# Four dense stages of a graph network: whole-row maps, index rows through the scalar bank, paired roots, products shared among three engines

## The edit

Maps: H keeps the layout of X, so four ScalarE operations of 160 columns stand where six were, and d2 stores H in one transfer. The scalar halves get into psS by four matmuls with the identity, each writing one half of the partitions, instead of two transposes. d0: the index rows are no longer loaded broadcast; a float copy of the index column (VectorE) is spread on a diagonal (GpSimd) and multiplied by ones into free columns of psS, and ScalarE's copy takes them along. d2: ScalarE takes the roots, for two groups at a time, in place of the Newton steps. d2 and d3: VectorE copies HvT out. d3: ScalarE computes the first product A1, VectorE adds the second to it, GpSimd adds XT. Some lags move by one.

```diff
-            MAP = STATS + 2
-            TURN, MUL, STORE = MAP + 1, MAP + 2, MAP + 3
+            MAP = STATS + (3 if kind == 2 else 2)
+            TURN, MUL, STORE = MAP + 1, MAP + 2, MAP + (4 if kind == 0 else 3)
...
+                def pair(t):
+
+                    if t and t.slot % 2 == 1:
+                        return [Tile(t.n - 1, t.slot - 1, t.turn, P), t]
+                    return [t] if t and isinstance(t.n, int) and t.n == groups - 1 else []
...
 # sync
-                                rows = rows_of(h2, t).rearrange("p (k q) c -> p k q c", k=2)
-                                sp.dma_start(rows[:, :, 0, S:D], H[0:n, b, :, 0:96]).then_inc(stored[b], 16)
-                                sp.dma_start(rows[:, :, 0, 0:S], H[0:n, b, :, 96:D]).then_inc(stored[b], 16)
-                                sp.dma_start(rows[:, :, 1, :], H[0:n, b, :, D:2 * D]).then_inc(stored[b], 16)
+                                sp.dma_start(rows_of(h2, t), H[0:n, b, :, :]).then_inc(stored[b], 16)
...
-                            for a in range(2):
-                                sp.dma_start(row[0:n, b, a, 0:n], idx2T[a:a + 1, bass.ds(t.n * P, n)].broadcast_to([n, n]))\
-                                  .then_inc(index_in[b], 16)
...
 # scalar
-                            for p in range(2):
-                                norm.map(t, H[0:n, b, p, 0:96], src[0:n, b, 2 * p, S:D], 2 * p)
-                                norm.map(t, H[0:n, b, p, 96:D], src[0:n, b, 2 * p, 0:S], 2 * p)
-                                ins = norm.map(t, H[0:n, b, p, D:2 * D], src[0:n, b, 2 * p + 1, :], 2 * p + 1)
+                            for q in range(G):
+                                ins = norm.map(t, H[0:n, b, q, :], src[0:n, b, q, :], q)
                             ins.then_inc(norm.done, 1)
-                        t = tile(STATS + 1)
-                        if t and not newton:
-                            norm.root(act, t)
+                        if kind != 2:
+                            t = tile(STATS + 1)
+                            if t:
+                                norm.root(act, t)
...
-                            nc.scalar.copy(HvT[:, b, 0:G * t.rows], psV[0:96, b, 0:G * t.rows]).then_inc(v_out, 1)
-                            nc.scalar.copy(HsT[:, b, 0:2 * t.rows], psS[:, b, 0:2 * t.rows]).then_inc(s_out, 1)
+                            if kind < 2:
+                                nc.scalar.copy(HvT[:, b, 0:G * t.rows], psV[0:96, b, 0:G * t.rows]).then_inc(v_out, 1)
+                            if kind == 0:
...
+                                    nc.scalar.copy(HsT[:, b, :], psS[:, b, :]).then_inc(s_out, 1)
...
+                            else:
+                                nc.scalar.copy(HsT[:, b, 0:2 * t.rows], psS[:, b, 0:2 * t.rows]).then_inc(s_out, 1)
+                        t = tile(MUL) if kind == 3 else None
+                        if t:
+                            n, b = t.rows, t.slot
...
+                            for p in range(2):
+                                if positive(2 * t.n + p + 1):
+                                    act.wait_ge(product, 2 * t.n + p + 1)
+                                for q in (2 * p, 2 * p + 1):
+                                    ins = nc.scalar.activation(A1[0:n, b % 2, q, :], psO[0:n, q, 0:D], ACT.Copy, scale=NA[0:n, b, q, 0:1])
+                                ins.then_inc(part_a, 1)
+                        for t in pair(tile(STATS + 1)) if kind == 2 else []:
+                            norm.root(act, t)
...
 # tensor
-                            for p in range(2):
-                                tr = nc.tensor.transpose(psS[:, b % 2, p * n:(p + 1) * n], H[0:n, b, p, 96:224], ident[0:n, 0:n])
+                            for q in range(G):
+                                half, p = slice(S * (q % 2), S * (q % 2) + S), q // 2
+                                tr = nc.tensor.matmul(psS[half, b % 2, p * n:(p + 1) * n], H[0:n, b, q, 0:S], ident[0:n, 0:n], start=True, stop=True)
+                            if kind == 0:
+                                pe.wait_ge(ix["spread"], t.n + 1)
+                                for a in range(2):
+                                    tr = nc.tensor.matmul(psS[0:n, b % 2, 2 * P + a * P:2 * P + a * P + n], ones[0:n, 0:n], diag[0:n, b % 2, a, 0:n],
+                                                          start=True, stop=True)
...
 # gpsimd, d0
+                                nc.gpsimd.tensor_tensor(diag[0:n, b % 2, :, 0:n], repeat(ident[0:n, 0:n], 1, 2), repeat(colf[0:n, b, :], 2, n),
+                                                        ALU.mult).then_inc(ix["spread"], 1)
...
 # gpsimd, d3, after XT in each step
+                            t = tile(MUL)
+                            if t:
+                                n, b = t.rows, t.slot
+                                if positive(2 * (t.n + 1)):
+                                    pool.wait_ge(pair_used, 2 * (t.n + 1))
+                                pool.wait_ge(residual_ready, t.n + 1)
+                                nc.gpsimd.tensor_tensor(Y[0:n, b, :, :], Y[0:n, b, :, :], XT[0:n, b, :, :], ALU.add).then_inc(summed, 1)
...
 # vector, add_half of d3
-                                for q in (2 * p, 2 * p + 1):
-                                    ins = nc.vector.scalar_tensor_tensor(A1[0:n, b % 2, q, :], psO[0:n, q, 0:D], NA[0:n, b, q, 0:1],
-                                                                         XT[0:n, b, q, :], ALU.mult, ALU.add)
-                                ins.then_inc(part_a, 1)
                                 if positive(2 * t.n + p + 1):
                                     dve.wait_ge(part_a, 2 * t.n + p + 1)
...
 # vector, index_step of d0: tile(1), and eq at tile(MUL)
+                            nc.vector.tensor_copy(colf[0:n, b, :], col[0:n, b, :]).then_inc(ix["widened"], 1)
...
 # vector, step; the branch with the Newton steps goes
+                        t, tr, tm = tile(STATS), tile(MAP - 1), tile(MUL)
+                        if tm and kind >= 2:
...
+                            nc.vector.tensor_copy(HvT[:, b, 0:G * tm.rows], psV[0:96, b, 0:G * tm.rows]).then_inc(v_out, 1)
...
+                            norm.statistics(dve, t, [(X2 if kind == 2 else X)[0:t.rows, t.slot, q, :] for q in range(G)])
+                        if tm:
+                            add_half(tm)
+                        if tr:
+                            norm.scales(dve, tr)
```

More of the change, by code:

```diff
@@ L317, in dense_phase @@
         def dense_phase(tag, kind):
-            newton = kind == 2
             STATS = 3 if kind == 2 else 1
-            MAP = STATS + 2
-            TURN, MUL, STORE = MAP + 1, MAP + 2, MAP + 3
+            MAP = STATS + (3 if kind == 2 else 2)
+            TURN, MUL, STORE = MAP + 1, MAP + 2, MAP + (4 if kind == 0 else 3)
             source = (x, x1, x1, x3)[kind]
@@ L332, in dense_phase @@
                 X = sb("X", [P, NB, G, D])
-                H = sb("H", [P, NB, 2, 2 * D])
-                HsT, HvT = sb("HsT", [P, 2, 256]), sb("HvT", [96, 2, 512])
+                H = sb("H", [P, NB, G, D])
+                HsT, HvT = sb("HsT", [P, 2, 512 if kind == 0 else 256]), sb("HvT", [96, 2, 512])
                 Y = sb("Y", [P, NB, G, 192 if kind == 1 else D])
                 if kind == 0:
-                    col, row = sb("col", [P, NB, 2], I32), sb("row", [P, NB, 2, P], I32)
+                    col, colf = sb("col", [P, NB, 2], I32), sb("colf", [P, NB, 2])
+                    diag, ones = sb("diag", [P, 2, 2, P]), sb("ones", [P, P])
                     eq, early = sb("eq", [P, NB, 2, P]), sb("early", [P, 2, 2, P])
@@ L342, in dense_phase @@
                     index_in, index_stored = ring_sems("ix_in"), ring_sems("ix_stored")
-                    ix = {n: sem("ix_" + n) for n in ("compared", "masked", "counted", "offset", "moved", "ready")}
+                    ix = {n: sem("ix_" + n) for n in ("widened", "ones", "spread", "compared", "masked", "counted", "offset", "moved", "ready")}
                 if kind == 2:
@@ L408, in index_step @@
                             if positive(t.n - (NB - 1)):
-                                sp.wait_ge(ix["ready"], t.n - (NB - 1))
+                                sp.wait_ge(ix["widened"], t.n - (NB - 1))
                             sp.dma_start(col[0:n, b, :], idx2[bass.ds(t.n * P, n), :]).then_inc(index_in[b], 16)
-                            for a in range(2):
-                                sp.dma_start(row[0:n, b, a, 0:n], idx2T[a:a + 1, bass.ds(t.n * P, n)].broadcast_to([n, n]))\
-                                  .then_inc(index_in[b], 16)
-                        t = tile(5)
+                        t = tile(MUL + 2)
                         if t:
@@ L422, in _ @@
                     for b in range(NB):
-                        sp.wait_ge(stored[b], (64 if kind == 2 else 16) * ((groups - 1 - b) // NB + 1))
```

(136 more changed lines are left out.)

## What the kernel has to compute

```python
h = jnp.maximum(_layernorm(x, axis=-1), 0.0)
x = x + _L0_gnn_ref(h, edge_index, ...)      # the three other layers alike
...
def _layernorm(x, axis=-1, eps=1e-05):
    m = jnp.mean(x, axis=axis, keepdims=True)
    v = jnp.var(x, axis=axis, keepdims=True)
    return (x - m) / jnp.sqrt(v + eps)
...
# the part of a layer that every node needs, here that of the first
u0 = u0 + xs @ Lu_s * INV8
u1 = u1 + jnp.einsum('nui,uw->nwi', xv, Lu_v) * INV_SQRT32
...
# and of the fourth: two products a node, each times an attribute of the node
ssa, sva = fctp_scalar_attr(xs, xv, node_attr, Ws_sc_a, Wv_sc_a)
ssc, svc = fctp_scalar_attr(xs, xv, node_crystal_attr, Ws_sc_c, Wv_sc_c)
```

## Where the time went without the edit

| | us |
|---|---|
| median of 3 runs | 5410.95 |
| lowest, highest | 5404.62, 5413.91 |
| profiled execution, its time | 5400.72 |
| profiled execution, its span | 5399.0 |

### One profiled run, no edit

How to read it: one execution, slowest core, us unless ns; L and a number is a source line. 1 busy time by engine, 2 the same in 40 slices (tenths; PEclk the granted TensorE clock), 3 DMA queues, 4 the chain that set the end, 5 groups by cost and what they waited for, 6 DMA issues and landing times. The chain is left out here.

```text
span 5399.0 us, 116506 instructions
## 1 busy us (share of the span) xinstructions
PE 4005.7 (74%) x29310; PEld 3537.5 (66%) x29310; DVE 4300.8 (80%) x13362; ACT 2793.8 (52%) x8236; POOL 3115.4 (58%) x2653
## 2 busy tenths in 40 slices
PE   4765888888888888877878755676788477775776
PEld 4664667677777776766677754666787466674665
DVE  6886999999999999987776648999533387776998
ACT  5775555555555555548975535666322133334666
POOL 1112888888888888860025546666455477773232
PEclk8786898888888888889998976656777588777899
DMA  7997111111111111106643336777444233335555
GB/s 204 204 201 154 34 39 31 38 32 38 31 35 35 35 35 35 24 9 204 224 129 63 64 42 226 244 243 244 84 56 54 33 42 43 43 39 158 195 194 174
DMA packets 671979, 541.37 MB, mean 100 GB/s; under 512 B 355764, under 2 KB 526076, under 8 KB 671406
## 3 DMA queue, kind: packets, MB, share of 16 engines
q1 hardware_dynamic: 585630, 463.38, 30.8%
q0 software_dynamic: 86032, 73.97, 9.5%
HBM read 291.83 MB, written 245.21 MB: 99 GB/s over the span
## 5 line engine op out<-in xcount | busy, mean ns | idle before, releaser
L309 ACT ACTIVATE d_H<-d_X,d_shift,d_rstd 128x96 f32<-128x96 f32 (+2 forms) x2352 | 905.4, 463 | 526.3 <-DVE d_shift L304 524.7
L490 PE MATMUL d_psV<-K,d_H 128*96 128x128 f32 (+1 forms) x1568 | 308.7, 330 | 605.4 <-ACT d_H L309 604.1
L699 POOL DMA_INDIRECT e_X<-x,e_index x392 | 440.9, 1125 | 492.3 <-DMA e_index<-idx 366.3
L1652 ACT COPY e_OT<-e_psZ 128x512 f32<-128x512 f32 (+1 forms) x980 | 535.1, 582 | 244.1 <-PE e_psZ L1764 235.5
L1872 DVE TENSOR_TENSOR e_prod<-e_T,e_ak 128x2048 f32<-128x2048 f32 x294 | 654.4, 2281 | 4.7 <-issue 4.4
L1895 DVE TENSOR_REDUCE e_R<-e_prod 128x32 f32<-128x2048 f32 x294 | 653.1, 2278 | 0.0
L490 PEld LDWEIGHTS d_psV<-K,d_H 128*96 128x96 f32 (+1 forms) x1568 | 186.6, 147 | 689.2 <-ACT d_H L309 548.6
L1630 POOL TENSOR_TENSOR e_outer_v<-e_ak 128x1024 f32<-128x1024 f32 x294 | 607.8, 2467 | 0.7 <-PE e_psZ L1764 0.7
L1607 POOL TENSOR_TENSOR e_outer_p<-e_XA 128x1024 f32<-128x1024 f32 x294 | 570.0, 1967 | 7.4 <-PE e_psZ L1764 5.6
L250 DVE BATCH_NORM_STATS2 d_bn<-d_X 128x6 f32<-128x160 f32 (+1 forms) x1568 | 414.9, 313 | 145.1 <-POOL d_X L562 64.0
L1777 PE MATMUL e_psU<-e_OT,W 128*64 128x128 f32 x7840 | 457.9, 277 | 0.5 <-ACT e_OT L1652 0.5
(11 more groups left out here) (233 smaller groups left out, 11322.6 us busy)
## 6 DMA issues: line engine op xcount, KB each, us to landing
d_X<-x SPq DMA_DIRECT2D x388, 320.0 KB, 6.3
x<-d_Y SPq DMA_DIRECT2D x194, 320.0 KB, 7.9
p<-d_Y SPq DMA_DIRECT2D x97, 384.0 KB
d_Pt<-p SPq DMA_DIRECT2D x97, 384.0 KB
t<-e_zero SPq DMA_DIRECT2D x97, 320.0 KB
d_T<-t SPq DMA_DIRECT2D x97, 320.0 KB
out<-d_Y SPq DMA_DIRECT2D x97, 320.0 KB
e_EQ<-same SPq DMA_DIRECT2D x388, 64.0 KB
```

Source lines behind the costliest of these rows:

```text
L309: return nc.scalar.activation(out_ap, in_ap, ACT.Relu, bias=self.shift[0:n, b, q:q + 1], scale=self.rstd[0:n, b, q:q + 1])
L490: nc.tensor.transpose(psV[0:96, b % 2, q * n:(q + 1) * n], H[0:n, b, q // 2, at:at + 96], ident[0:n, 0:n])
L699: return pool.indirect_dma_start(out=out_ap, out_offset=None, in_=tab, in_offset=bass.IndirectOffsetOnAxis(ap=index, axis=0))
L1652: nc.scalar.copy(OT[:, t.slot % 2, h, :, 0:n], psZ[:, (h + 1) % 2, :].rearrange("p (c q) -> p c q", c=4)[:, :, 0:n]).then_inc(q["half_out" ...
```

## Forecast, written ahead of the run

Each dense stage had its own bound: VectorE in the first, TensorE's 2.95 us in the second, engine loops in the third and fourth. Terms -40 - 25 - 76 + 105 = -36 us gave about 5370 us, range 5280 to 5445.

## Measured

The edit cost 5.4% of the run time.

The changed kernel takes 5706.33 us (median of 4 runs, 5702.46 to 5710.29) against 5412.43 us before: 1.0545 times the time, 95% interval 1.0527 to 1.0564, so 294 us slower. The profiled executions differ by 309 us in span (5707.9 against 5399.0).

| stage | before, us | after, us | difference | after, us a group |
|---|---|---|---|---|
| d0 | 434.0 | 550.2 | +116 | 5.6 |
| d1 | 310.8 | 296.6 | -14 | 3.0 |
| d2 | 535.0 | 468.9 | -66 | 4.8 |
| d3 | 489.4 | 756.0 | +267 | 7.7 |

The account below looks back on a forecast made before the run.

Parts of the forecast that it names:

- the loop and the hold: Fourth stage: ScalarE's products, VectorE's scales and the next map form one loop; the shift, beside GpSimd's addition, ready after 1.65 us.
- The fourth stage: Fourth dense stage, 78 groups: 6.2 us a group against 5.1 before, 105 us lost.
- that sum: Fourth-stage loop: maps 1.7 us, root and HsT copy 0.6, products 1.5, VectorE pair 0.7, scales 1.65; with hops 6.2.
- The case that the forecast set aside: Fourth stage: the shift slips in ahead of GpSimd's addition, the stage stays level and the kernel nears 5270 us.
- The first stage: First dense stage: broadcast index loads go, VectorE replaces DMA as limit at about 4.1 us a group, 40 us saved.
- The second stage: Second dense stage: ScalarE's four maps for six save about 0.6 us; TensorE ends near 2.95 us a group, 25 saved.
- The third stage: Third dense stage: Newton steps, 3.5 us of VectorE a group, go; 4.85 us a group expected, 76 us saved.
- two loops at 4.85 us: Third stage limits: GpSimd's X2 additions, statistics and addition, about 4.7 us with hops; ScalarE's order with two table loads.
- The slow end that the forecast named: Fourth loop reaches 6.4 us while the third stage's ScalarE order gives back half its gain: kernel 5455 us.

## Looking back

### Why the prediction was wrong

The forecast was 36 us faster; measured were 294 us slower. The main cause lies in the fourth dense stage (+267 us), where VectorE's small shift operation is held by a GpSimd addition that the change put beside it, in a loop that the change also closed, and where the copy of HvT, moved to VectorE behind that shift, puts TensorE into the loop too. A second lies in the first stage (+116 us), where VectorE copies an index column one step after its load. Against the forecast, which had counted the loop and the hold, the fourth stage is 162 us worse and the first 156.

- *The fourth stage: ScalarE's products stand behind its map, the next map behind the scales, the scales behind VectorE's use of the products, and the shift waits for GpSimd's addition; 6.2 us a group, 105 us lost.* The loop and the hold were right. The shift took 1509 ns beside an addition of 1530 ns; with the addition delayed until the shift was written it took 160 ns, and the stage fell from 765 to 507 us. The terms that the sum had came to 5.9 us a group. The Trainium skill, page "SBUF — State Buffer", section "Who interferes with whom", says that the ports which VectorE and GpSimd share are held as an exclusive lock, that a VectorE instruction with two SBUF inputs contends with a GpSimd instruction that reads SBUF, and that the order of issue decides who blocks. The trace agrees: the shift, with two inputs in SBUF, starts 0.04 to 0.05 us behind the addition and ends with it, while four statistics operations with one input take 0.98 to 0.99 us beside GpSimd's addition of XT, and 0.99 us in the kernel before without it.
- *What that sum left out, and the step that failed: the copy of HvT, moved from ScalarE to VectorE, has no term in the fourth stage.* It stands behind the held shift and ahead of the multiplication of the same step, so TensorE came into the loop, and ScalarE waited for TensorE's products 188 us in the stage, 1.9 us a group. TensorE stood idle 2.9 us for the copy in each of two steps in the trace, and the granted clock was 0.73 in the stage against 0.92 before. At the upper clock level a step took 6.35 us, 0.42 of it ScalarE's wait; a step mostly at the lower took 8.53, 2.61 of it that wait. The mean became 7.7 us. With the copy back on ScalarE, a step ahead, the stage took 600 us against 765, the wait nearly vanished and every step took 6.2 to 6.3 us. That this is the forecast value is in part luck: such a step holds the copy on ScalarE, which the sum had not, and spends 1.23 us on the four products where the sum gave them 1.5. So 105 us were forecast, 267 measured. What lowered the clock was not tested by itself; without the hold, the copy still on VectorE, 0.97 was granted.
- *The case that the forecast set aside: a shift that is not held, and a fourth stage that stays level.* With the addition delayed and the copy back on ScalarE it took 473 us, against 489 in the kernel before.
- *The first stage: the loads of broadcast index rows go, VectorE becomes the limit at 4.1 us, 40 us saved.* This step failed in sign. The DMA share did fall, 0.96 to 0.62. But the new float copy was counted only as work of VectorE (168 ns) and not by the age of what it reads: it needs the index column one step after its load, where the old comparison needed it two steps after. The column, issued behind 640 KB of other transfers, took 6.9 us to arrive, and VectorE stood idle 146.6 us for it. With the copy one step later the stage took 433 us against 588 and 597. It then is level with 434 before, so the 40 us did not come either, and VectorE is not full: it is busy 3.8 us of the 4.4 that a group takes. Its waits for loads fell only from 43 us in the stage before to 33 (21.5 for the column, 11.2 for X; the DMA share is still 0.86), and its own work grew by about as much, 12 us, with the new copy.
- *The second stage: 25 us saved by four maps for six.* Right in kind, 14 us measured; TensorE, with the added matmul records, is busy 184 of 200 us there.
- *The third stage: Newton steps out, two loops at 4.85 us, 76 us saved.* 4.8 us a group, 66 us saved; the old group was 5.46 us over the whole stage, not the 5.6 of the stretch that the forecast went by.

The slow end that the forecast named, 5455 us, does not come out of its own terms either: 20 us more in the fourth stage and 38 given back in the third make 5428 us from 5370.

That the three misplaced operations are the whole loss is shown by mending them together: 0.9767 times the time before, 126 us faster. The gains of the change were there, above all in the third stage (467 us against 535); three orders of work hid them.

### What to carry to other kernels

In a software pipeline whose engines each work in the order of their code, cost a moved operation by its place before its duration: list what it waits for, in which step that is made, and what stands behind it on its new engine; where the list returns to itself within one step, the sum of the loop is the step, however idle every engine looks. Here an operation of 0.16 us with two SBUF inputs, on such a loop, took 1.51 us beside a GpSimd addition; holding that addition back until the shift was written gave 258 us. When a lag shrinks, look at how old the data is, above all small loads issued behind large ones.

### What the runs showed of the hardware

A load of 1 KB was usable 6.9 and 8.1 us after its issue in two steps of d0, behind a load and a store of 320 KB each on the same queue; the 320 KB loads of X themselves landed in 4.7 us and the stores of Y in 7.7 (medians of 69).

A wait on VectorE can cost twice where TensorE stands in the same loop. On the chip of the experiments, with the shift held, d3 was granted 0.72, nearly all steps took 6.2 to 8.5 us, and the stage 764.9 us, 195.3 of them ScalarE's waits for TensorE's products. Without the hold the grant was 0.97 from 5000 to 5250 us, most steps took 5.0 to 5.1 us, and the stage 507.0 us, 64.7 of them such waits: 128 us came from the shift itself and 131 from the waits. With TensorE out of the loop and the shift still held, a grant of 0.88 cost nothing that shows: the steps were 6.2 to 6.3 us throughout.

Four matmuls with the identity, which fill the two halves of the partitions of psS in turn, took 0.66 us as eight records at the upper clock level, where two transposes took 0.38 us before. In d1 that adds 0.28 us of TensorE a group, in a stage that gained 14 us of the 25 forecast.
